# Source numbers of the cold edge blocks: a broadcast load from DRAM in place of two spreading matmuls

## What was changed

`src_hi`, `src_lo`, the two instructions that make them and the two matmuls per cold block go. Instead the queue of SyncE issues for each cold block a load of its 512 int32 source numbers, broadcast to all 128 partitions (256 KB written), into one of two buffers in SBUF, ahead of the load of the block's window; DVE's comparison reads that buffer instead of the PSUM bank. A buffer is loaded again once the comparison of two blocks before is done. DVE's first row of the degree count no longer waits for `src_lo`. The last block has a short load, and DVE fills its rest. (A second branch, for other inputs, gets the same loads.)

```diff
-        src_hi = sb("src_hi", [P, G * P], bf16)
-        src_lo = sb("src_lo", [P, G * P], bf16)
...
+        src_row = part(scratch, room, [2, K * P], i32)
...
+            def row_in(b, m):
+                wait_from(sp, s_same, b - 1)
+                one_row = lambda v: v.rearrange("(o n) -> o n", o=1)
+                if isinstance(b, int) and b == NBC - 1:
+                    n = K * P - EPAD
+                    sp.dma_start(src_row[:, m, 0:n], one_row(src_d[E - n:E]).broadcast_to([P, n])).then_inc(s_row[m], 16)
+                else:
+                    sp.dma_start(src_row[:, m, :], one_row(src_d[bass.ds(b * (K * P) + HB * (K * P), K * P)]).broadcast_to([P, K * P])).then_inc(s_row[m], 16)
...
             def sp_turn(i, like):
...
                 for n, at in enumerate(starts_of):
+                    row_in(S4 * i + n, n % 2)
                     wait_from(sp, s_msg, 2 * (S4 * (i - 1) + n + 1))
                     sp.dma_start(window[:, n * K, :], table_d[bass.ds(at, P), :]).then_inc(s_window[n], 16)
...
-            pool.wait_ge(s_split, 1)
-            nc.gpsimd.tensor_tensor(src_lo[0:Q, :], src_n[0:Q, :], src_hi[0:Q, :], ALU.subtract).then_inc(s_split, 1)
...
-                    act.wait_ge(s_nat, 2)
-                    nc.scalar.copy(src_hi[0:Q, :], src_n[0:Q, :]).then_inc(s_split, 1)
...
-            dve.wait_ge(s_split, 2)
             tiles_of_x(dve, degrees)
...
                 wait_from(dve, s_mix, b - 1)
-                dve.wait_ge(s_row, b + 1)
-                nc.vector.tensor_tensor(same[:, m, :, :], bank[0][:, :].rearrange("p (k n) -> p k n", n=P),
+                if isinstance(b, int) and b == NBC - 1:
+                    dve.wait_ge(s_same, b - 1)
+                    me.link(nc.vector.memset(src_row[:, m, K * P - EPAD:K * P], PADSRC))
+                dve.wait_ge(s_row[m], 32 * i + 16 * (n // 2 + 1))
+                nc.vector.tensor_tensor(same[:, m, :, :], src_row[:, m, :].rearrange("p (k n) -> p k n", n=P),
                                         chunks(srcT, ks, qq).broadcast_to([P, K, P]), ALU.is_equal).then_inc(s_same, 1)
...
-            def src_rows(i, half):
-
-                to = bank[0][:, :]
-                pick = identb[0:Q, bass.ds(i, 1)] if not isinstance(i, int) else identb[0:Q, i:i + 1]
-                pick = pick.broadcast_to([Q, P])
-                mm(to, pick, src_hi[0:Q, half * K * P:(half + 1) * K * P], start=True, stop=False)
-                mm(to, pick, src_lo[0:Q, half * K * P:(half + 1) * K * P], start=False, stop=True).then_inc(s_row, 1)
...
-            pe.wait_ge(s_split, 2)
...
-                    b, bl, q = S4 * i + n, S4 * like + n, 2 * i + n // 2 + HQ
-                    wait_from(pe, s_same, b)
-                    src_rows(q, n % 2)
+                    b, bl = S4 * i + n, S4 * like + n
```

More of the change, by code:

```diff
@@ L288, in gnn_ffn_kernel @@
         slow_step, slow_src, slow_to = (part(arena, 2 * D + 2 + n, [1]) for n in range(3))
+        src_row = part(scratch, room, [2, K * P], i32)
+        assert room + 2 * K * P <= 5 * GP
         same = part(scratch, 5 * GP, [2, K, P])
@@ L327, in gnn_ffn_kernel @@
         s_turned = sem("s_turned")
-        s_split = sem("s_split")
         s_w3, s_rest = sem("s_w3"), sem("s_rest")
@@ L338, in gnn_ffn_kernel @@
         s_scaled, s_table, s_early, s_copied = sem("s_scaled"), sem("s_table"), sem("s_early"), sem("s_copied")
-        s_row = sem("s_row")
+        s_row = [sem(f"s_row{n}") for n in range(2)]
         s_tri, s_seg, s_hidx, s_oht, s_cnt, s_cntb, s_total = (sem(n) for n in ("s_tri", "s_seg", "s_hidx", "s_oht", "s_cnt", "s_cntb", "s_total"))
@@ L478, in own_in, with gathered_turn @@
                     sp.dma_start(own[n], table_d[bass.ds(u * P, P), :]).then_inc(s_own[n], 16)
+            def row_in(b, m):
[6 more added lines that the diff above has]
+                    sp.dma_start(src_row[:, m, :], one_row(src_d[bass.ds(b * (K * P) + HB * (K * P), K * P)]).broadcast_to([P, K * P])).then_inc(s_row[m], 16)
+            def gathered_turn(i, like):
+                for n in range(S4):
+                    row_in(S4 * i + n, n % 2)
+                    u, ul = tile_at(i, like, n)
+                    if 0 <= ul < NT:
+                        own_in(u, ul, n)
             def sp_turn(i, like):
@@ L498, in _ @@
                 sp.sem_inc(s_near, 16 * NS)
[L499 to L504, removed]
+                turns(sp, gathered_turn)
             sp.wait_ge(s_scattered, 1)
```

## The program it belongs to

```python
support = layernorm(x) @ W + b
deg  = segment_sum(concat(edge_weight, ones), concat(dst, self))
xs   = support * deg[:, None] ** -0.5
msgs = xs[cols] * vals[:, None]                  # cols = dst, vals = edge_weight
agg  = segment_sum(msgs, rows, num_segments=n)   # rows = src, unsorted
x = x + agg * deg[:, None] ** -0.5
x = x + ffn(layernorm(x))                        # 2 of 8 experts, one choice for all rows
```

## Where the time went without the edit

| what | before |
|---|---|
| time, median of 3 | 1704.37 us |
| profiled execution, time / span | 1702.94 us / 1701.3 us |
| mean granted TensorE clock | 0.916 |
| busy: PE, DVE, POOL, ACT | 1384.7, 1341.1, 1181.8, 641.8 us |
| scatters on POOL | 544, busy 852.9 us |
| bytes moved by DMA | 172.62 MB |

### One profiled run, no edit

How to read it: one execution, slowest core, us unless ns; L and a number is a source line. 1 busy time by engine, 2 the same in 40 slices (tenths; PEclk the granted TensorE clock), 3 DMA queues, 4 the chain that set the end, 5 groups by cost and what they waited for, 6 DMA issues and landing times.

```text
span 1701.3 us, 32277 instructions
## 1 busy us (share of the span) xinstructions
PE 1384.7 (81%) x8002; PEld 1129.1 (66%) x8002; DVE 1341.1 (79%) x4705; ACT 641.8 (38%) x1673; POOL 1181.8 (69%) x893
## 2 busy tenths in 40 slices
PE   5999968798988887999999999997511228999996
PEld 4777755555555666877888787886411117999996
DVE  6888859998888787888988888885309986778786
ACT  6777452222222222332333333333202446444443
POOL 5111228888888888888888888888867742667775
PEclk9999969899999898999999999999855559999998
DMA  9920056777766667777777777777668721000000
GB/s 298 411 100 0 1 174 93 106 90 89 86 89 90 88 88 101 96 98 99 108 98 102 99 103 102 99 101 95 84 93 263 236 75 55 25 25 25 25 25 28
DMA packets 161771, 172.62 MB, mean 101 GB/s; under 512 B 16053, under 2 KB 155746, under 8 KB 161672
## 3 DMA queue, kind: packets, MB, share of 16 engines
q0 software_dynamic: 78336, 71.34, 37.3%
q1 hardware_dynamic: 81472, 98.40, 17.7%
q10 hardware_dynamic: 1864, 1.85, 0.4%
HBM read 61.20 MB, written 110.32 MB: 101 GB/s over the span
## 4 chain that ended last, share of the span: by engine, by line
DMA 29%; PE 17%; issue 17%; POOL 10%; DVE 7%; POOLq 1%; DVEq 1%; ACT 1%; SPq 0%; ACTq 0%
DMA sums_d<-arena,rows_to 28%; POOL sums_d L650 9%; PE bank L1798 8%; PE bank L1785 8%; DVE x L1344 1%; DVE h L1266 1%; DVE h L1265 1%; DVE hT L1214 1%; DVE stats L1308 1%; DVE hT L1219 0%; DVE hT L1211 0%; PE bank L1667 0%; DMA arena<-sums_d 0%; DMA hid<-in_L_ffn_W_dram 0%; DVE mv L1314 0%
## 5 line engine op out<-in xcount | busy, mean ns | idle before, releaser
L650 POOL DMA_INDIRECT sums_d<-arena,rows_to x544 | 852.9, 1568 | 195.0 <-issue 116.2
L1667 PE MATMUL bank<-arena,hT 128*128 128x256 f32 x1088 | 275.8, 399 | 0.0
L933 ACT COPY arena<-bank 128x512 f32<-128x512 f32 x272 | 159.4, 586 | 294.7 <-PE bank L1667 273.4
L1667 PEld LDWEIGHTS bank<-arena,hT 128*128 128x128 f32 x1088 | 210.4, 202 | 28.1 <-ACT arena L933 0.2
L617 POOL TENSOR_TENSOR rstd<-var,half_power 128x1 f32<-128x1 f32 (+2 forms) x87 | 62.1, 714 | 231.5 <-ACT var L864 141.6
L926 ACT COPY hT<-bank 128x512 f32<-128x512 f32 x136 | 79.7, 586 | 313.4 <-PE bank L1657 313.4
L1677 PE MATMUL bank<-h,hT 128*128 128x294 f32 (+2 forms) x480 | 143.4, 399 | 50.3 <-DVE h L1246 46.2
L1657 PEld LDWEIGHTS bank<-hT 128*128 128x128 f32 x1088 | 146.4, 199 | 55.8 <-issue 41.5
L1657 PE MATMUL bank<-hT 128*128 128x128 f32 x1088 | 153.0, 285 | 21.1 <-issue 13.5
L1266 DVE TENSOR_SCALAR h<-iota,hT 128x128 f32<-128x128 f32 x441 | 163.7, 372 | 0.0
L1214 DVE TENSOR_SCALAR hT<-iota,edge 128x128 f32<-128x128 f32 x544 | 154.4, 370 | 0.0
(11 more groups left out here) (238 smaller groups left out, 3169.5 us busy)
## 6 DMA issues: line engine op xcount, KB each, us to landing
sums_d<-hT SPq DMA_DIRECT2D x40, 640.0 KB, 11.7
arena<-sums_d SPq DMA_DIRECT2D x96, 256.0 KB, 3.8
arena<-table_d SPq DMA_DIRECT2D x136, 128.0 KB, 2.5
sums_d<-arena,rows_to POOLq DMA_INDIRECT x544, 3.8
h<-table_d SPq DMA_DIRECT2D x54, 128.0 KB, 3.2
out_dram<-edge SPq DMA_DIRECT2D x12, 512.0 KB
table_d<-h SPq DMA_DIRECT2D x6, 896.0 KB, 4.3
x<-in_x_dram SPq DMA_DIRECT2D x5, 896.0 KB
```

The source lines that it names most:

```text
L650: pool.indirect_dma_start(out=sums_d[j], out_offset=bass.IndirectOffsetOnAxis(ap=rows_to[:, n, j:j + 1], axis=0), in_=sums[:, n * K + j, : ...
L933: nc.scalar.copy(sums[:, n * K + 2 * c:n * K + 2 * c + 2, :], bank[2 + c][:, :].rearrange("p (k n) -> p k n", n=D)).then_inc(s_sums, 1)
L1667: last = mm(bank[2 + c][:, (j % 2) * D:(j % 2 + 1) * D], mixT[:, n % 2, j, :], window[:, n * K + (j if gathered else 0), :], start=True, s ...
```

## A guess before measuring

The prediction took POOL's scatters to bound the cold blocks. It summed 1704.4 + 6.7 (later start) - 1.5 (preparation) + 1 (added DMA in the stage) = 1710.6 us, and expected 1710 us, between 1703 and 1721 us.

## Measured

Change in run time: +1.4%.

The kernel with the change takes 1728.28 us (median of five, 1724.62 to 1730.69) against 1704.37 us: a ratio of 1.0139, 95% interval 1.0128 to 1.015. The change makes the kernel 24 us slower. The profiled execution was the fastest of the five (1724.62 us, a span of 1722.9 us against 1701.3 us), so the traces show 21.6 us of it.

A forecast was written before the change was run, and what follows sets the result against it.

The forecast's parts named there:

- what bounds the stage: In the cold blocks, POOL's 544 scatters at 1.87 us each set the pace; two matmuls fewer on PE per block buy nothing.
- the later start: At block 0, the comparison waits for a row load issued after the table is written, so the first scatter comes 6.7 us later.
- the preparation: Before the first scatter, ACT loses a 1.04 us cast and DVE may start up to 2.6 us earlier; 1.5 us given back.
- the term for the stage: In the cold blocks, 256 KB a block more on the DMA engines delays scatters little; 1 us allowed in all.
- some 2 us of slack: Between a scatter and that of the block before, 7.5 us earlier, some 2 us are left, so most delays vanish.
- opposite risk: In the cold blocks, row loads always meet the same scatter and use up its 2 us, for 1725 us and more.

## Review

### Why the kernel became slower, and what the prediction had wrong

The forecast was 1710 us, between 1703 and 1721; measured were 1728.28 us. The direction was right, and so was the statement of what sets the pace. The size was not: the prediction put 1 us for the stage of the cold blocks, and the profiled executions show 15.1 us there (14.7 us of longer scatters and 0.4 us of idle time).

**The main cause** is that DVE's comparison moved from one tensor in PSUM and one in SBUF to two in SBUF, and so came to hold up POOL. The kernel's cold blocks go at the pace at which POOL issues 544 indirect scatters, with 0.30 us between them. Usually a scatter takes 1.54 us; one that begins while such a comparison runs ends 1.42 us after the comparison does, where that is later. In the kernel after, 65 of the 544 scatters had a comparison running in their first 0.2 us and took 1.853 us on average; 56 of them ended 1.42 us after the comparison. In the kernel before, with the row in PSUM, 71 scatters met it so and took 1.547 us. All scatters together took 867.6 us instead of 852.9, 14.7 of the 21.6 us between the profiled executions. With the comparison made of instructions with one tensor and a scalar, and all loads of the change kept, the scatters went to 850.3 us and the kernel to 1711.92 us. With one more comparison of two SBUF tensors, and no loads, in the kernel before, the scatters went from 852.9 to 863.0 us. The TensorE clock is no rival for the longer scatters: the mean granted clock fell from 0.916 to 0.890 with the change, but was 0.887 in the kernel with the one-tensor comparison, whose scatters took 850.3 us.

The Trainium skill, in "GPSIMD Engine Reference", section Specifications, says that GpSimd shares its SBUF interfaces with VectorE, with contention from instructions in a two-port mode "or with two SBUF inputs". The traces agree for the second kind, with the 1.547 us (row in PSUM) against 1.853 us (both in SBUF) above; no run here tried the first kind by itself.

**Right: what bounds the stage.** The prediction said that scatters on POOL set the pace, so that two matmuls fewer per block would buy nothing. PE lost 272 matmuls and 30 us of busy time (1384.7 to 1355.1), POOL's idle time did not move, and the stage got no shorter.

**Right, within 0.4 us: the later start.** The prediction said that the first comparison would wait for a load that SyncE issues only after the table is written, 6.7 us. The comparison came at 242.59 instead of 237.04 us, 5.55 us later, and the first scatter 5.56 us later. That figure is net of the preparation, for which the prediction gave back 1.5 us; DVE began 3.05 us earlier there (21.15 against 24.20), but ACT's first instruction behind the table came only 0.98 us earlier (236.19 against 237.17). So the load cost 6.53 us where 6.7 were forecast, and net 5.2 us had been forecast for what measured 5.56. With the first two rows loaded before the table the first scatter came 3.7 us earlier and the kernel took 1721.46 us.

**Wrong: the term for the stage.** The 1 us ("I allow 1 us in all") looked at the DMA engines only. A scatter waits for that of the block before to land, with some 2 us of slack by the prediction's count, and it asked whether the added loads would use this up. They did not: the time from issue to landing went from 3.8 to 4.1 us at the median, and POOL's idle time stayed at 166 us. With the loads alone added to the kernel before, the scatters took 851.5 us and the kernel 1708.44 us, against 852.9 us and 1703.45 us without them, and 2.8 us of the difference were a start that this experiment delayed by itself. The step that failed is the one before that: the 1.57 us that POOL needs to issue a scatter was taken for a constant that the change leaves alone. It depends on what DVE reads meanwhile, and rose to 1.595 us on average. The diff showed that the comparison's first operand changed from `bank[0]` to `src_row`, and the prediction used that line for the later start only.

The trace of the kernel before held a sign of this. Its scatters ranged from 1535 to 1859 ns. DVE has another, shorter instruction of two SBUF tensors (line 1219 of that kernel, 0.28 us). The 87 scatters that had it running in their first 0.2 us took 1.629 us, the other 457 took 1.556 us. This pair ends at 258.09 and 256.68 us, 1.41 us apart:

```profile
256.39 0.29 DVE L1219 CUSTOM_DVE_ANT_0 hT<-hT,before 128x128 f32<-128x128 f32 x1
...
256.44 1.65 POOL L650 DMA_INDIRECT sums_d<-arena,rows_to  x1 [0.30 <-issue]
```

No run varied that instruction.

**Near the measured time by luck: the "opposite risk".** The prediction named 1725 us and more as a risk, for a reason that did not happen: it had the row loads eat the slack of one scatter per block, which would show as idle time of POOL.

The rest, under 1 us in the profiled executions, lies after the last scatter, and was not looked into. Nor was the spread of the times taken apart (6.1 us over the five runs after; 1.0 us over the five before, and 6.4 us over the fourteen of the kernel before beside the experiments). How many scatters happen to start under a comparison may be part of it, but the kernel with the one-tensor comparison, where that costs nothing, spread by 4.1 us too; the cause stays open.

### What to carry to other kernels

When an engine that shares work with POOL changes where its operands come from, look at POOL's own busy time, not only at its waits. A move from PSUM to SBUF that saves matmuls can cost more on a stage paced by POOL's DMA issue than the matmuls were worth: here 14.7 us, against matmuls that bought nothing. In the trace, minimum, median and maximum of one instruction tell a constant cost from a collision (here the median stayed at 1.54 us and the maximum went from 1.86 to 2.18 us); the neighbours in time of the long ones name the cause. A load that replaces on-chip work should be issued before the wait that the whole stage hangs on, or its latency is paid once (6.53 us here).

### Unexpected of the hardware

Only the beginning of a scatter can be held up. A two-tensor comparison that runs when the scatter starts puts the scatter's end 1.42 us behind the comparison's end, in the kernel after (1.98 us for the scatter at 767.98) and with the f32 comparison added to the kernel before without loads (1.99 us at 826.65) alike. So the delay depends on how much of the comparison is left: a scatter that began 0.57 us into the 0.68 us of a comparison (at 783.34 us) took 1.54 us, and one that began 0.08 us ahead of one (at 798.70 us) took 2.18 us. A comparison that starts in the middle of a scatter, as at 771.41 us, costs nothing (1.56 us): the 89 scatters of the kernel after into which one came more than 0.25 us after their start took 1.555 us on average. A comparison of one tensor and a scalar per partition, all in SBUF, costs nearly nothing either: in the kernel with such comparisons the 67 scatters that began under them took 1.566 us, the others 1.563 us.
